# Quantised feed-forward stage: residual as one scaling, h rounded on ScalarE, u rounded by halves

## The diff under test

The normed residual and the gate's factor are folded into one scaling, X * (1 + g * rstd) - g * mean * rstd, and g goes into the factor of the narrow product, so that one operation on VectorE takes the place of two. The first half of h's rounding moves to ScalarE, and its conversion on VectorE stands between the third and the fourth product of u. The rounding of u, its conversion and the wait of its transposes go by halves of 1024 columns. The chains of the two scales are one operation shorter each, with one of their operations no longer waited for in the chain. On ScalarE the residual row and the weights' piece now stand ahead of u's rounding, and GpSimd's part of a piece waits for the third product of u one step later than its ScalarE part.

```diff
-        ms, mrstd = c.sb("ms", [P, NT]), c.sb("mrstd", [P, NT])
+        ms, slope, shift = c.sb("ms", [P, NT]), c.sb("slope", [P, NT]), c.sb("shift", [P, NT])
...
-        FIRST = 3
+        FIRST = 2
...
                 at = 2 * PIECE * i
                 pool.wait_ge(s_hi, i + 1)
-                pool.wait_ge(s_u, 4 * (i + FIRST + 1))
+                pool.wait_ge(s_u, 4 * (i + FIRST + 1) + 3)
                 pool.tensor_tensor(flat16[:, at + PIECE:at + 2 * PIECE], flat[:, PIECE * (i + 1):PIECE * (i + 2)],
                                    flat16[:, at:at + PIECE], ALU.subtract).then_inc(s_lo, 1)
...
             for s in range(NT):
                 weighted(s, s % 2)
-                if s >= FIRST + 1 and s - FIRST - 1 < PIECES:
-                    lower(s - FIRST - 1)
+                if s >= FIRST + 2 and s - FIRST - 2 < PIECES:
+                    lower(s - FIRST - 2)
...
             def turn_u(s, q, first):
-                pe.wait_ge(s_uq, s + 1)
                 if not first:
                     pe.wait_ge(s_uT, 2 * s)
                 for j in range(HC):
+                    if j % 8 == 0:
+                        pe.wait_ge(s_uq, 2 * s + 1 + j // 8)
                     last = nc.tensor.transpose(psU[:, j, :], uq[:, q, j * P:(j + 1) * P], k.identb[:])
                 last.then_inc(s_uT_ps, 1)
...
                 pe.wait_ge(s_wout, 4)
                 pe.wait_ge(s_uT, 2 * s + 2)
                 if not first:
-                    pe.wait_ge(s_o, s)
+                    pe.wait_ge(s_x, s)
                 for j in range(HC):
...
                 t = bass.ds(s, 1)
-                act.activation(res[:, q, :], k.X[:, s, :], ACT.Identity, scale=rstd[:, t], bias=mrstd[:, t]).then_inc(s_res, 1)
...
             def round_u(s, q):
...
                 act.wait_ge(s_sc2, s + 1)
-                act.activation(u[:, q, :], u[:, q, :], ACT.Identity, scale=sc2[:, q:q + 1],
-                               bias=k.round[:, 0:1]).then_inc(s_mag, 1)
+                for half in (slice(0, HID // 2), slice(HID // 2, HID)):
+                    act.activation(u[:, q, half], u[:, q, half], ACT.Identity, scale=sc2[:, q:q + 1],
+                                   bias=k.round[:, 0:1]).then_inc(s_mag, 1)
+
+            def round_h(s, q):
+                act.wait_ge(s_hs, s + 1)
+                act.activation(hw[:, q, :], hw[:, q, :], ACT.Identity, scale=sc[:, q:q + 1],
+                               bias=k.round[:, 0:1]).then_inc(s_hm, 1)
...
             def upper(i, first=False):
                 if first:
...
-            def step(s, q, first=False, second=False, more=True, last=False):
-                if not first:
-                    normed(s - 1, 1 - q, second)
+            def step(s, q, first=False, second=False, more=True, last=False, piece=None, begin=False):
                 if not last:
                     silu(s, q, (0, 1))
                 if not first:
                     turned_u(s - 1, 1 - q)
                 if not last:
-                    silu(s, q, (2, 3))
+                    silu(s, q, (2,))
+                    if more:
+                        round_h(s + 1, 1 - q)
+                    silu(s, q, (3,))
                     if more:
                         turned_h(s + 1, 1 - q)
+                if not first:
+                    normed(s - 1, 1 - q, second)
+                if piece is not None:
+                    upper(piece, begin)
+                if not last:
                     round_u(s, q)
...
             act.wait_ge(s_norms, 1)
+            round_h(0, 0)
             turned_h(0, 0)
             step(0, 0, first=True)
             step(1, 1, second=True)
-            step(2, 0)
+            step(2, 0, piece=0, begin=True)
             act.wait_ge(s_norms, 2)
-            step(3, 1)
-            upper(0, first=True)
-            step(4, 0)
-            upper(1)
-            with act.Fori(2, NT // 2 - 1) as j:
+            step(3, 1, piece=1)
+            step(4, 0, piece=2)
+            with act.Fori(2, NT // 2 - 2) as j:
                 for q in (1, 0):
-                    step(2 * j + 2 - q, q)
-                    upper(2 * j - 1 - q)
+                    step(2 * j + 2 - q, q, piece=2 * j - q)
+            step(NT - 3, 1, piece=PIECES - 1)
+            step(NT - 2, 0)
             step(NT - 1, 1, more=False)
             step(NT, 0, last=True)
...
             dve.tensor_scalar(vpe[:], k.mv[:, :, 1], LN_EPS, None, ALU.add).then_inc(s_vpe, 1)
-            link(dve.tensor_scalar(back[:], k.wmean[:], 1.0 / QB, None, ALU.mult))
+            dve.tensor_copy(back[:, 0:1], k.wmean[:, 0:1])
+            link(dve.tensor_tensor(back[:, 1:2], k.wmean[:, 1:2], k.gates[:, 2:3], ALU.mult))
...
-                dve.scalar_tensor_tensor(mrstd[:, ts], k.mv[:, ts, 0], -1.0, rstd[:, ts], ALU.mult, ALU.mult).then_inc(s_norms, 1)
+                before(dve.scalar_tensor_tensor(shift[:, ts], k.mv[:, ts, 0], -1.0, rstd[:, ts], ALU.mult, ALU.mult))
+                dve.tensor_scalar(shift[:, ts], shift[:, ts], k.gates[:, 2:3], None, ALU.mult)
+                dve.tensor_scalar(slope[:, ts], rstd[:, ts], k.gates[:, 2:3], 1.0, ALU.mult, ALU.add).then_inc(s_norms, 1)
...
             def cut_out(i):
...
-            def scales(link, amax, scale, factor, inverse, q):
-
-                link(dve.tensor_scalar(amax[:, q:q + 1], amax[:, q:q + 1], Q_EPS, None, ALU.max))
-                link(dve.reciprocal(scale[:, q:q + 1], amax[:, q:q + 1]))
-                link(dve.tensor_tensor(factor[:, q:q + 1], amax[:, q:q + 1], inverse, ALU.mult))
+            PREP, WIDE = 3, 3
+
+            def scales(link, amax, scale, factor, mean, q, done):
+
+                link(dve.tensor_scalar(amax[:, q:q + 1], amax[:, q:q + 1], Q_EPS, 1.0 / QB, ALU.max, ALU.mult))
+                link(dve.tensor_tensor(factor[:, q:q + 1], amax[:, q:q + 1], mean, ALU.mult))
+                dve.reciprocal(scale[:, q:q + 1], amax[:, q:q + 1]).then_inc(done, 1)
...
             def normed_h(s, q):
...
             def prepare_h(s, q, link):
                 dve.wait_ge(s_hw, s + 1)
                 link(dve.tensor_reduce(am[:, q:q + 1], hw[:, q, :], AX.X, ALU.max, apply_absolute_value=True))
-                scales(link, am, sc, fx, back[:, 0:1], q)
-                link(dve.tensor_scalar(sc[:, q:q + 1], sc[:, q:q + 1], QB, None, ALU.mult))
-                link(dve.tensor_scalar(hw[:, q, :], hw[:, q, :], sc[:, q:q + 1], ROUND, ALU.mult, ALU.add))
-
+                scales(link, am, sc, fx, back[:, 0:1], q, s_hs)
+
+            def finish_h(s, q):
+                dve.wait_ge(s_hm, s + 1)
                 dve.tensor_scalar(hq[:, q, :], hw[:, q, :], ROUND, None, ALU.subtract).then_inc(s_hq, 1)
...
             def gate(s, q, chunks):
...
             def scale_u(s, q, link):
                 dve.wait_ge(s_u, 4 * s + 4)
                 link(dve.tensor_reduce(am2[:, q:q + 1], u[:, q, :], AX.X, ALU.max, apply_absolute_value=True))
-                scales(link, am2, sc2, f2, back[:, 1:2], q)
-                dve.tensor_scalar(sc2[:, q:q + 1], sc2[:, q:q + 1], QB, None, ALU.mult).then_inc(s_sc2, 1)
+                scales(link, am2, sc2, f2, back[:, 1:2], q, s_sc2)
...
             def whole_u(s, q):
-                dve.wait_ge(s_mag, s + 1)
-                dve.tensor_scalar(uq[:, q, :], u[:, q, :], ROUND, None, ALU.subtract).then_inc(s_uq, 1)
+                for n, half in enumerate((slice(0, HID // 2), slice(HID // 2, HID))):
+                    dve.wait_ge(s_mag, 2 * s + 1 + n)
+                    dve.tensor_scalar(uq[:, q, half], u[:, q, half], ROUND, None, ALU.subtract).then_inc(s_uq, 1)
...
             def final(s, q, first=False):
                 if not first:
...
                     dve.bn_stats(k.st[:, s - 1, :], k.X[:, s - 1, :])
                 dve.wait_ge(s_o_ps, s + 1)
                 dve.wait_ge(s_res, s + 1)
-                dve.scalar_tensor_tensor(res[:, q, :], psO[:], f2[:, q:q + 1], res[:, q, :], ALU.mult, ALU.add).then_inc(s_o, 1)
-                dve.wait_ge(s_o, s + 1)
-                dve.scalar_tensor_tensor(k.X[:, s, :], res[:, q, :], k.gates[:, 2:3], k.X[:, s, :],
-                                         ALU.mult, ALU.add).then_inc(s_x, 1)
+                dve.scalar_tensor_tensor(k.X[:, s, :], psO[:], f2[:, q:q + 1], res[:, q, :], ALU.mult, ALU.add).then_inc(s_x, 1)
...
             link = Chain(dve, s_dve)
             mean_square(0)
...
             prepare_h(0, 0, link)
+            finish_h(0, 0)
             cut_out(0)
             gate(0, 0, (0, 1))
             prepare_h(1, 1, link)
-            gate(0, 0, (2, 3))
+            gate(0, 0, (2,))
+            finish_h(1, 1)
+            gate(0, 0, (3,))
             scale_u(0, 0, link)
             factors(1)
             cut_out(1)
...
...
```

(17 more changed lines are left out.)

## The program it belongs to

```python
QB = 127
def _act_quant(x):
    scale = QB / max(max(|x|, axis=-1), 1e-5)
    return clip(round(x * scale), -QB - 1, QB) / scale
def _bitlinear(x, w):            # _weight_quant gives -1, 0 or 1 times the mean magnitude
    return einsum('bsd,od->bso', _act_quant(x), _weight_quant(w))

def _L0_ffn_ref(x, w_norm, w_gv, w_out):
    h = x * rsqrt(mean(x * x, axis=-1, keepdims=True) + 1e-5) * w_norm
    value, gate = split(_bitlinear(h, w_gv), 2, axis=-1)      # 512 -> 2 * 2048
    u = value * silu(gate)
    return x + _bitlinear(u, w_out)                           # 2048 -> 512
...
x = x + tanh(g_ffn[0]) * _L0_ffn_ref(_layernorm(x, axis=-1), ...)
```

## The kernel as it stood

| | us |
|---|---|
| median of 3 runs | 1318.55 (1317.03 to 1319.59) |
| the profiled execution's own time; its span | 1323.86; 1321.8 |
| the stage's token steps | from about 144 to 384 of the span |
| VectorE busy in 250 to 270 of the span | 19.05 |
| TensorE, ScalarE, GpSimd busy in the same 20 us | 17.32, 10.14, 3.81 |
| granted clock of TensorE in the same 20 us | 1.00 |

### Profiler output for the unedited kernel

How to read it: one execution, slowest core, us unless ns; L and a number is a source line. 1 busy time by engine, 2 the same in 40 slices (tenths; PEclk the granted TensorE clock), 3 DMA queues, 4 the chain that set the end, 5 groups by cost and what they waited for, 6 DMA issues and landing times. The chain is left out here.

```text
span 1321.8 us, 21371 instructions
## 1 busy us (share of the span) xinstructions
PE 1028.3 (78%) x7198; PEld 558.9 (42%) x7199; DVE 738.3 (56%) x1345; ACT 609.5 (46%) x1028; POOL 596.9 (45%) x591
## 2 busy tenths in 40 slices
PE   4640498888838878889889997998969999999920
PEld 2320243333313444455455544443325556555600
DVE  3899689999936766545664562145712222222225
ACT  1675256656625877567675655221102333323300
POOL 1100302322320888678787857610745322465245
PEclk8885799999965888889999998998989999999965
DMA  8212041111139911001000000015584453687248
GB/s 316 125 36 91 29 202 39 55 41 39 38 80 339 389 58 22 9 25 21 2 33 2 1 9 25 2 35 161 196 287 143 145 181 106 206 287 255 81 141 256
DMA packets 87573, 148.98 MB, mean 113 GB/s; under 512 B 23504, under 2 KB 41680, under 8 KB 86608
## 3 DMA queue, kind: packets, MB, share of 16 engines
q1 hardware_dynamic: 69184, 108.35, 23.9%
q10 hardware_dynamic: 13200, 22.95, 5.3%
q0 software_dynamic: 5120, 16.78, 3.9%
HBM read 92.20 MB, written 55.85 MB: 112 GB/s over the span
## 5 line engine op out<-in xcount | busy, mean ns | idle before, releaser
L1503 DVE TENSOR_REDUCE mid_mx<-mid_psM 128x1 f32<-128x512 f32 x256 | 168.6, 685 | 66.4 <-PE mid_psM L940 64.4
L1349 ACT ACTIVATE routed_place<-mid_psS 128x512 f32<-128x512 f32 x256 | 149.6, 602 | 71.5 <-PE mid_psS L949 70.3
L1221 POOL TENSOR_TENSOR routed_place<-routed_place 128x512 bf16<-128x512 f32 x161 | 162.3, 1038 | 0.1
L1768 POOL TENSOR_TENSOR routed_place<-routed_place 128x3840 bf16<-128x3840 f32 x14 | 92.2, 6586 | 150.5 <-DMA routed_place<-in_w2T 150.5
L547 PE MATMUL ffn_psG<-first_wgv,ffn_hqT 128*128 128x512 bf16 x512 | 121.3, 388 | 15.3 <-DVE ffn_u L715 13.7
L940 PE MATMUL mid_psM<-mid_KT,routed_place 96*128 96x512 bf16 x256 | 109.3, 431 | 8.8 <-DVE mid_mx L1503 8.6
L949 PE MATMUL mid_psS<-routed_place,mid_KT 98*128 98x512 bf16 x256 | 104.9, 414 | 2.9 <-ACT routed_place L1349 2.3
L1980 DVE TENSOR_TENSOR moe_hT<-moe_psH,moe_hT 128x256 bf16<-128x256 f32 x40 | 17.0, 424 | 145.7 <-ACT moe_hT L1937 145.7
L1880 PE MATMUL moe_psY<-routed_place,moe_hT 128*128 x360 | 88.6, 390 | 6.1 <-issue 3.5
L963 PE MATMUL mid_psO<-mid_V,routed_place 128*128 128x66 bf16 x1024 | 67.9, 198 | 24.7 <-issue 11.8
L523 POOL TENSOR_TENSOR first_raw<-first_raw 128x1240 bf16<-128x1240 f32 x12 | 30.5, 2541 | 122.6 <-ACT first_raw L629 122.6
(11 more groups left out here) (253 smaller groups left out, 2138.4 us busy)
## 6 DMA issues: line engine op xcount, KB each, us to landing
tokens_sorted<-mid_hT SPq DMA_DIRECT2D x12, 1024.0 KB, 13.6
routed_place<-in_w1T SPq DMA_DIRECT2D x16, 704.0 KB, 5.0
routed_place<-in_w3T SPq DMA_DIRECT2D x16, 704.0 KB, 7.0
routed_xin<-tokens_sorted ACTq DMA_DIRECT2D x40, 256.0 KB, 2.7
experts_out<-moe_y ACTq DMA_DIRECT2D x40, 256.0 KB, 3.6
first_raw<-in_w_gvT SPq DMA_DIRECT2D x4, 2048.0 KB, 15.0
experts_out<-mid_hT SPq DMA_DIRECT2D x8, 1024.0 KB, 13.5
routed_place<-in_w2T SPq DMA_DIRECT2D x16, 512.0 KB, 8.0
```

Source lines behind the costliest of these rows:

```text
L1221: pool.tensor_tensor(E_lo[n % 3][:, c0:c1], E[n % 3][:, c0:c1], E_hi[n % 3][:, c0:c1], ALU.subtract).then_inc(s_elp, 1)
L1349: act.activation(E[n % 3][:, j * CH:(j + 1) * CH], psS[q % 3][:], ACT.Exp, scale=HEAD_SCALE).then_inc(s_e, 1)
L1503: dve.tensor_reduce(mx[:, G % 2, h, i:i + 1], psM[n % 2][:], AX.X, ALU.max, negate=True).then_inc(s_mx, 1)
L1768: eng.tensor_tensor(r.wlo[:, slot, 0:main], r.w[:, slot, 0:main], r.whi[:, slot, 0:main], ALU.subtract).then_inc(r.s_lo, 1)
```

## Measured

Run time went down by 2.4%.

The changed kernel takes 1287.63 us (median of 4 runs, 1284.56 to 1288.06) against 1319.07 us for the kernel before (4 runs): a ratio of 0.9757, with a 95% interval of 0.9735 to 0.9778, 31.4 us less. The profiled execution took 1287.4 us, with a span of 1285.3.

A forecast was written before the change was run, and what follows sets the result against it. TensorE was to bound a step at 12.6 us once VectorE lost the collision. Saving 1.8 us in 12 steps, 21 us, plus about 3 us at the stage's ends gave 1294 us, range 1288 to 1319.

The forecast's parts named there:

- one meeting: GpSimd's subtraction of a weights' piece starts 0.03 us after VectorE's normalisation of h, which takes 2.85 us; alone 0.49.
- The place behind the third product: New place of GpSimd's piece: VectorE's product from PSUM (0.70 us) and long reduction (2.29) expected not to be held up.
- TensorE becomes the bound: In steps with a piece, TensorE's matmuls of 10.9 us and transposes of 1.46 make 12.3, taken as 12.6.
- The addition of 0.3 us for the longer way to h's transposes: On TensorE, 12.3 raised to 12.6 us: h's transposes also wait for turned u, silu, product and h's conversion.
- VectorE's sum: VectorE's work per step falls from 14.38 to about 10.9 us, by 2.3, 0.49, 0.75 and 0.3.
- all 12 steps with a piece: Where the collision and TensorE's 1.25 us wait for u occur; 1.8 us saved in each, 21 us.
- The ends: At the stage's ends, the last token tile's split rounding and one residual pass less save about 3 us.
- the operations that VectorE is rid of: Per step off VectorE besides the collision: rounding h (0.49 us), one residual pass (0.75), two short operations (0.3).
- The race: After the third silu, the product (0.70 us) releases GpSimd's piece while ScalarE rounds h (0.80); VectorE's conversion needs both.
- a lead of 0.06 us: VectorE's expected head start for h's conversion over GpSimd's piece, as ScalarE starts its next operation up to 0.1 us early.
- The prediction's case: GpSimd wins, h's conversion takes about 2.85 us, a step 14.9, the kernel 1321 us; chance of slower 0.11.

## Review

### Why the prediction was right in direction and mechanism, and 6 us too high

**The cause, and it was named.** The forecast was 1294 us, and 1287.63 was measured. The prediction put the gain down to one meeting: GpSimd's subtraction of a weights' piece and VectorE's normalisation of h, which took 2.85 us instead of about 0.5 because of the piece. The runs show that this is the main cause of the outcome. With the piece alone moved, and VectorE's old sequence kept, the kernel took 1294.33 us, 25.1 of the 31.4 us. With all of the change but the piece put back on the normalisation, it took 1303.91. The kernel before shows it without a run: its two steps ahead of the first piece took 11.85 and 12.16 us between narrow products, those in which a piece meets the normalisation 14.24 to 14.39.

The Trainium skill, page "SBUF — State Buffer", section "Who interferes with whom", describes one pair of ports that VectorE and GpSimd share: with a VectorE operation in a two-port mode, whichever issues first has the pair for its whole length while "the other **fully blocks** (not throttle)". The traces agree on the block: the piece took 2.54 us and the normalisation ended 0.3 us behind it. Which of the two was first the records of the kernel before don't settle, as they start within 0.04 us of each other.

**The place behind the third product is quiet.** The prediction expected the product from PSUM and the reduction not to be held. The reduction of u took 2.29 us beside the piece and 2.29 before; the fourth product 0.75 us, where the products of before had a median of 0.742. The same section of the Trainium skill says that a reduction never contends on this chip, and that an operation with at most one input in SBUF, outside the two-port modes, does not; this trace agrees.

**TensorE becomes the bound: right, but its time for a step was mis-sized, and this is the step of the prediction that failed.** The prediction added up durations, 48 matmuls at 3.62 us per 16 and 1.46 us of transposes, to 12.3 us, and took 12.6. A step took 12.00. The 3.62 is the time from the first start to the last end, and the next group starts before that end: the narrow product starts at 253.83 and the next wide ones at 257.28, 3.45 us later. So the 48 matmuls cost 10.36 us; the 16 transposes hold TensorE for 0.89 and not 1.06, those of h for 0.23 and not 0.40; the gap ahead of h's transposes is 0.51 us, with the wait of 0.34 in it. The sum is 11.99. The trace of before held the right figure too: its narrow product started at 266.52 and the next wide ones at 269.98, 3.46 us later:

```profile
269.98 3.62 PE L547 MATMUL ffn_psG<-first_wgv,ffn_hqT 128*128 128x512 bf16 x16
```

The Trainium skill, page "TensorE: Matmul & The Clock Gate", section "Wait — 56ns, not 53.3ns?", gives 215.7 ns from start to start of matmuls of 512 columns at the upper clock; the trace agrees, with 3.45 us for 16 (215.6 ns each) at a granted clock of 1.00, the level of 2.4 GHz. The addition of 0.3 us for the longer way to h's transposes was sound in kind, as the wait of 0.34 shows, but it was put on top of a sum that held some 0.8 us of overlap.

**VectorE's sum.** The prediction let VectorE's work fall to about 10.9 us a step. Its own terms, 3.84 us off a step of 14.38, give 10.5, and the operations of a middle step add up to 10.6. As both are below TensorE's 12.0, this changed nothing.

**How many steps.** The prediction put the meeting in all 12 steps with a piece. It is in 11: the last piece falls in the step that has no next tile to normalise, and 12.17 us were enough for it before. So 11 steps of 2.38 us, 26.1, stand in place of 12 steps of 1.8, 21.6.

**The ends.** The prediction put them at 3 us; the trace has 4.6: 0.9 ahead of the first narrow product, 2.6 in the last two steps and 1.0 behind them. With the piece alone moved the ends gave 1.2 of these 4.6 us. The rest may come from the rounding by halves, one residual operation less and the shorter scales; the runs don't part these. So the shorter step gave 7.0 us more than was forecast, the twelfth step took 2.4 of them back, and the ends added 1.6: some 6 us more in all, and the time fell just below the range.

**The rest of the change.** The prediction took the operations that VectorE is rid of as part of what makes TensorE the bound. With the collision gone they, the rounding by halves and the new order on ScalarE are together worth little, since steps of 12.14 to 12.27 us were reached without them. The profiled executions put them at 2.9 us in 11 steps, where TensorE's wait of 0.6 us for u's conversion gives way to one of 0.34 for h's, and at 3.3 at the two ends of the stage; the times say 6 to 7 (25.1 against 31.4 us saved, 1294.33 against 1287.63 us). With the collision in place they are worth more, 14.38 against 13.64 us a step. No run takes them one by one.

**The race is real, and VectorE's lead in it larger than thought.** The prediction feared that GpSimd would start before VectorE's conversion of h, and gave VectorE a lead of 0.06 us. The lead is 0.23 us: ScalarE starts h's rounding 0.12 us before the silu ahead of it ends, the third product starts 0.10 us behind that silu's end, and GpSimd starts 0.15 us behind the product's end. With GpSimd released by the third silu, so that it is first by 0.63 us, the conversion took 2.19 us in place of 0.42, TensorE waited 2.11 us, a step was mostly 13.77 us and the kernel 1310.86. The prediction's case, GpSimd just ahead of the conversion, was not made; by an estimate from this run, a conversion that takes 2.85 instead of 2.19 us makes a step of 14.4 us, not the 14.9 that the prediction reckoned; in one step of the run the conversion took 2.56 us and the step 14.13. Released by h's rounding itself, GpSimd still started 0.08 us behind VectorE, the piece grew by 0.15 us and the kernel took 1289.03 us.

### What to carry to other kernels

When an operation of VectorE on SBUF operands shows several times the length of its equals, look for the GpSimd operation that started before it or within a few hundredths of a us of it, and move that one beside operations that don't meet it (here products from PSUM and reductions); this one move was worth 25 us, and all the rest of the change with it 6 to 7. To price the next bound, take the distance between the starts of successive groups on TensorE and not their durations, and look for steps of the kernel before that already run without the cost: two of them showed 12 us. Ask also which semaphore releases each of two such operations, for here a start of GpSimd 0.86 us earlier lost 23 us again.

### What was not expected of the hardware

The block works both ways, and hundredths of a us decide it. Where the conversion of h started 0.08 us ahead, GpSimd's piece showed 2.74 us instead of 2.54; where u's conversion (0.69 us) had started 0.11 us ahead, the piece showed 2.98. In both cases the record of the piece begins at its release, so the wait for the port lies inside its duration, and the piece ends 2.40 us behind the end of the conversion. A lead of 0.03 us in the records is not enough. In 5 of the 11 meetings of the kernel before the normalisation's record starts 0.03 us ahead of the piece's and in 6 it starts 0.04 us behind; in all 11 it was the normalisation that was held, to 0.28 us behind the piece's end. With the piece at 273.97 us the normalisation starts at 273.94 and takes 2.85 us; with the piece at 259.59 its row is

```profile
259.63 2.79 DVE L700 TENSOR_SCALAR ffn_hw<-kept_X,kept_mv,ffn_rms 128x512 f32 x1
```

So the start of a record is not yet the moment at which an operation holds the port; when that is, no run shows. And rounding u in halves is not free on ScalarE: 2.38 us for the pair against 2.09 for the whole.
